# The first filter product of a graph convolution on row halves of TensorE

**Profile.** One profiled execution on the slowest core, in us unless ns is written; L12 is line 12 of the kernel. 1 busy time (PEld: TensorE's weight loads), 2 busy tenths in 40 slices (PEclk: granted clock), 3 DMA queues, 4 the chain that ended last, 5 costly groups with the idle time before them and its releaser, 6 DMA issues. The chain is left out here.

```text
span 3993.0 us, 40889 instructions
## 1 busy us (share of the span) xinstructions
PE 3380.4 (85%) x12635; PEld 1911.5 (48%) x12636; DVE 2308.6 (58%) x3331; ACT 1346.9 (34%) x2945; POOL 2040.3 (51%) x1879
## 2 busy tenths in 40 slices
PE   6888977999919999557598799999999972999994
PEld 6885433444405544334475344444444452445552
DVE  8862246999976777710323688888888842011111
ACT  0121103555510000211231577777777741000000
POOL 2777776777636777767677444444444402000002
PEclk9999988999959999769698899999999995999997
DMA  2002027888867777356211433333333306232422
GB/s 86 3 3 45 3 44 204 233 230 230 210 115 222 221 215 213 83 163 212 67 10 10 131 91 91 92 95 95 93 91 91 93 15 217 102 118 80 155 77 85
DMA packets 242715, 462.36 MB, mean 116 GB/s; under 512 B 104792, under 2 KB 115120, under 8 KB 242311
## 3 DMA queue, kind: packets, MB, share of 16 engines
q0 software_dynamic: 120000, 305.04, 29.5%
q1 hardware_dynamic: 120263, 151.20, 11.9%
q10 hardware_dynamic: 2304, 4.20, 0.3%
HBM read 410.92 MB, written 48.61 MB: 115 GB/s over the span
## 5 line engine op out<-in xcount | busy, mean ns | idle before, releaser
L2721 PE MATMUL edges_sum_p<-edges_msg,edges_hot 128*125 128x512 f32 x1408 | 618.9, 592 | 1.6 <-DVE all_XT L2589 1.6
L2529 POOL DMA_INDIRECT edges_rows_g<-T,edges_idx x352 | 436.4, 1240 | 151.9 <-issue 82.3
L170 POOL DMA_INDIRECT rec<-sent_recs,sent_place x330 | 403.1, 1221 | 193.5 <-issue 101.0
L170 POOL DMA_INDIRECT rec<-sent_recs,all_place x320 | 388.2, 1213 | 147.5 <-issue 107.6
L1417 POOL DMA_INDIRECT gat_xl<-XL,gat_recs x360 | 353.4, 982 | 181.9 <-issue 107.2
L1774 PE MATMUL sums_sum_p<-gat_xl,sums_hot 128*125 128x512 f32 x720 | 401.7, 651 | 40.5 <-issue 38.9
L2066 PE MATMUL moe_up_p<-moe_xt,moe_W 128*128 128x512 f32 (+10 forms) x1280 | 397.8, 473 | 6.8 <-DMA moe_W<-in_L_ffn_W 4.5
L2721 PEld LDWEIGHTS edges_sum_p<-edges_msg,edges_hot 128*125 128x125 f32 x1408 | 257.9, 188 | 300.3 <-issue 300.3
L2708 PE MATMUL edges_w_p<-filters_wf,edges_ht 128*128 128x512 f32 x704 | 321.6, 600 | 6.1 <-ACT edges_w_p L2657 6.1
L2066 PEld LDWEIGHTS moe_up_p<-moe_xt,moe_W 128*128 128x128 f32 x1280 | 241.0, 193 | 166.3 <-issue 91.5
L2645 ACT ACTIVATE edges_msg<-edges_msg,edges_recs 128x128 f32<-128x128 f32 x1056 | 317.8, 387 | 3.4 <-DVE edges_msg L2578 3.4
(11 more groups left out here) (476 smaller groups left out, 5917.5 us busy)
## 6 DMA issues: line engine op xcount, KB each, us to landing
moe_W<-in_L_ffn_W SPq DMA_DIRECT2D x16, 1024.0 KB, 8.3
moe_W<-in_L_ffn_w_gate SPq DMA_DIRECT2D x8, 2048.0 KB, 7.7
moe_W<-in_L_ffn_w_up SPq DMA_DIRECT2D x8, 2048.0 KB, 13.6
moe_W<-in_L_ffn_w_down SPq DMA_DIRECT2D x8, 2048.0 KB, 18.5
scores_rows_r<-scores_rows SPq DMA_DIRECT2D x15, 750.0 KB
moe_rows<-moe_zeros SPq DMA_DIRECT2D x1, 6400.0 KB
gat_xl<-XL,gat_recs POOLq DMA_INDIRECT x360, 3.8
edges_rows_g<-T,edges_idx POOLq DMA_INDIRECT x352, 3.6
```

The source lines that it names most:

```text
L170: self.nc.gpsimd.indirect_dma_start(out=self.dram[:, :], out_offset=IndirectOffsetOnAxis(ap=self.place[:, j:j + 1], axis=0), in_=self.recs ...
L2529: nc.gpsimd.indirect_dma_start(out=rows_g[:, b, q, :], out_offset=None, in_=table[:, :], in_offset=IndirectOffsetOnAxis(ap=idx[:, b, q:q + ...
L2721: last = nc.tensor.matmul(sum_p[0:TR, part * 512:(part + 1) * 512], hot[:, b, q], msg[:, b, q, F1 + part * 512:F1 + (part + 1) * 512], sta ...
```

**Old kernel.**

- time, median of 3: 3990.64 us
- profiled execution: 3994.82 us, span 3993.0 us
- PE busy in the span: 3380.4 us (85%)
- sums in `sum_p`, from first to last start: 2239.0 to 3225.5 us, 1408 passes
- busy in 2500 to 3000 us: PE 500.00, DVE 424.01, ACT 375.39, POOL 238.70 us
- granted TensorE clock there: 1.00

**Task.**

```python
def _L1_gnn_ref(x, idx_i, idx_j, f_ij, rcut_ij, r_ij, ..., Wf1, bf1, Wf2, bf2, ...):
    sj = xs[idx_j]                      # rows gathered by source node
    vj = xv[idx_j]
    u = r_ij / jnp.linalg.norm(r_ij, axis=-1, keepdims=True)
    ...
    h = shifted_softplus(f_ij @ Wf1 + bf1)          # f_ij: edges x 20, Wf1: 20 x 128
    W = (h @ Wf2 + bf2) * rcut_ij[:, None]          # the filters
    m_s = s2 * W[:, :2 * F]
    m_v = (v2.reshape(e, 2 * F, 3) * W[:, 2 * F:4 * F, None]).reshape(e, 6 * F)
    ...
    agg = jax.ops.segment_sum(x_ij, idx_i, num_segments=n)
```

**Change tried.** A record pair, 52 numbers, now stands at partitions 0 to 51 and another at 64 to 115 of `ft`. `wf1` holds two layouts of the weights instead of four. Each of the four products contracts 52 rows from partition 0 or 64, and the two halves write to two banks of `h_p`; the order alternates between halves. `fs` is cleared once and is 128 wide. The turned records lie in the second bank of `h_p`, so the turn waits until ScalarE has finished the group before.

```diff
--- before.py
+++ after.py
@@ -628,7 +628,7 @@
 
     def __init__(self, s, m, Wf1, bf1, Wf2, bf2):
         self.m, self.args = m, (Wf1, bf1, Wf2, bf2)
-        self.wf1 = s.sb("wf1", [P, Q, F1])
+        self.wf1 = s.sb("wf1", [P, 2, F1])
         self.wf2_in = s.sb("wf2_in", [P, 4 * F1])
         self.wf2 = s.sb("wf2", [P, 4, F1])
         self.bf1_c = s.sb("bf1_c", [P, 1])
@@ -644,8 +644,8 @@
         Wf1, bf1, Wf2, bf2 = self.args
         sp.wait_ge(self.wf1_zero, 1)
         for q in range(Q):
-            first = q * REC1 + REC1 - F_RBF
-            sp.dma_start(self.wf1[first:first + F_RBF, q], Wf1).then_inc(self.loaded, 16)
+            first = (q // 2) * (P // 2) + (q % 2) * REC1 + REC1 - F_RBF
+            sp.dma_start(self.wf1[first:first + F_RBF, q % 2], Wf1).then_inc(self.loaded, 16)
         sp.dma_start(self.wf2_in[:], Wf2[:, 0:4 * F1]).then_inc(self.loaded, 16)
         sp.dma_start(self.bf1_c[:], bf1.rearrange("(p o) -> p o", o=1)).then_inc(self.loaded, 16)
         sp.dma_start(self.bf2_in[:], bf2[0:4 * F1].unsqueeze(0).broadcast_to([P, 4 * F1])).then_inc(self.loaded, 16)
@@ -2484,16 +2484,18 @@
         rows_g = s.sb("rows_g", [P, 2, Q, D])
         hot = s.sb("hot", [P, 2, Q, TR])
         past = s.sem("past")
-        fs = s.sb("fs", [P, Q * REC1])
-        ft = s.sb("ft", [Q * REC1, P])
+        HALF, PAIR = P // 2, 2 * REC1
+        fs = s.sb("fs", [P, P])
+        ft = s.sb("ft", [P, P])
         ab = s.sb("ab", [P, Q * P])
         hx = s.sb("hx", [P, Q * P])
         ht = s.sb("ht", [P, Q * P])
         msg = s.sb("msg", [P, 2, Q, MW])
         dot = s.sb("dot", [P, Q, F1])
         vy = s.sb("vy", [P, Q, 3, F1])
-        f_p = s.ps("f_p")
-        h_p = s.ps("h_p")
+        h_p = s.ps("h_p", 2)
+        h_pair = h_p[:].rearrange("p (r c) -> p r c", r=2)[:, :, 0:2 * P]
+        f_p = h_p[:, 512 + 2 * P:512 + 3 * P]
         w_p = s.ps("w_p", 4)
         sum_p = s.ps("sum_p", 2)
         names = ("loaded0", "loaded", "idx_ready", "hot_made", "f_staged", "f_turned", "f_kept",
@@ -2502,6 +2504,7 @@
         S = {n: s.sem(n) for n in names}
         act_past = s.sem("act_past")
         bias_kept, made_past, w_cleared = s.sem("bias_kept"), s.sem("made_past"), s.sem("w_cleared")
+        fs_cleared = s.sem("fs_cleared")
         (loaded0, loaded, idx_ready, hot_made, f_staged, f_turned, f_kept, h_done, h_ln,
          h_made, w_done, c_made, b_made, vector_made, msg_made, summed, added, chain, used0, used1, aorder) = (S[n] for n in names)
         rows_used = [used0, used1]
@@ -2619,18 +2622,20 @@
 
                 def stage(i, c):
                     n, b, k = at(i, c)
-                    nc.scalar.copy(fs[:], recs[:, n, :]).then_inc(f_staged, 1)
+                    nc.scalar.copy(fs[:].rearrange("p (r c) -> p r c", r=2)[:, :, 0:PAIR],
+                                   recs[:, n, :].rearrange("p (r c) -> p r c", r=2)).then_inc(f_staged, 1)
 
                 def keep(i, c):
                     n, b, k = at(i, c)
                     act.wait_ge(f_turned, n + 1)
-                    nc.scalar.copy(ft[:], f_p[0:Q * REC1, 0:P]).then_inc(f_kept, 1)
+                    nc.scalar.copy(ft[:], f_p).then_inc(f_kept, 1)
 
                 def hidden(i, c):
                     n, b, k = at(i, c)
                     act.wait_ge(h_done, n + 1)
                     a = Order(act, aorder, n * 3)
-                    a.link(nc.scalar.activation(hx[:], h_p[:], ACT.Identity, bias=bf1_c[:, 0:1]))
+                    a.link(nc.scalar.activation(hx[:].rearrange("p (r c) -> p r c", r=2), h_pair, ACT.Identity,
+                                                bias=bf1_c[:, 0:1]))
                     a.link(nc.scalar.activation(ab[:], hx[:], ACT.Abs))
                     a.link(nc.scalar.activation(ab[:], ab[:], ACT.Exp, scale=-1.0))
                     nc.scalar.activation(ab[:], ab[:], ACT.Ln, bias=half[:, 0:1], scale=0.5).then_inc(h_ln, 1)
@@ -2668,6 +2673,8 @@
                     if next1:
                         vectors(i, c + 1)
 
+                nc.scalar.copy(fs[:], zeros[:, 0:P]).then_inc(fs_cleared, 1)
+                act.wait_ge(fs_cleared, 1)
                 act.wait_ge(loaded0, 16)
                 stage(0, 0)
                 keep(0, 0)
@@ -2687,16 +2694,22 @@
 
             @block.tensor
             def _(pe):
-                def turn(i, c):
+                def turn(i, c, past=True):
+
                     n, b, k = at(i, c)
+                    if past:
+                        pe.wait_ge(h_ln, n)
                     pe.wait_ge(f_staged, n + 1)
-                    nc.tensor.transpose(f_p[0:Q * REC1, 0:P], fs[:], m.ident[:]).then_inc(f_turned, 1)
+                    nc.tensor.transpose(f_p, fs[:], m.ident[:]).then_inc(f_turned, 1)
 
                 def hidden(i, c):
                     n, b, k = at(i, c)
                     pe.wait_ge(f_kept, n + 1)
-                    for q in range(Q):
-                        last = nc.tensor.matmul(h_p[:, q * P:(q + 1) * P], wf1[0:Q * REC1, q], ft[:], start=True, stop=True)
+                    for j in range(2):
+                        for r in range(2):
+                            rows = slice(r * HALF, r * HALF + PAIR)
+                            last = nc.tensor.matmul(h_p[:, r * 512 + j * P:r * 512 + (j + 1) * P], wf1[rows, j], ft[rows, :],
+                                                    start=True, stop=True)
                     last.then_inc(h_done, 1)
 
                 def filters(i, c):
@@ -2738,7 +2751,7 @@
                 for q in range(Q):
                     last = nc.tensor.matmul(w_p[:, q * 512:(q + 1) * 512], zeros[:, 0:P], zeros[:], start=True, stop=True)
                 last.then_inc(w_cleared, 1)
-                turn(0, 0)
+                turn(0, 0, past=False)
                 hidden(0, 0)
                 step(0, -1, now=False)
                 step(0, 0, first=True)
```

**Predicted.** TensorE was taken to bound the edges' stretch; its 28 us saving was limited by VectorE's waits to 24 us, less a little for the stretch's ends: 22 us, so 3969 us, range 3960 to 3998.

**After the run.** New time over old: 0.9982, so close to no change.

| | before | after |
|---|---|---|
| time, median of 20 runs each | 3990.51 us | 3983.98 us |
| ratio, 95% interval | | 0.9982 [0.9976, 0.9988] |
| profiled span | 3993.0 us | 3983.4 us |
| sums, start of first to start of last pass | 2239.0 to 3225.5, 986.5 us | 2235.7 to 3217.6, 981.9 us |

The kernel is 6.5 us faster, far less than the 22 us forecast. The stretch of the edges became 4.6 us shorter in the one profiled execution of each kernel. It also began 3.3 us earlier, but that start lies anywhere between 2234.4 and 2242.9 us in the kernels of this document, so it isn't put down to the change. The median measures the kernel, and the stretch shows the change's own share; the other 1.9 us are not explained.

What follows compares the result with a forecast made beforehand.

Steps and rivals of the forecast that it cites:

- TensorE sets the pace, 11.30 us a group: Second layer's edges: TensorE bounds the kernel, 512 edges every 11.30 us, 88 groups in some 990 us, passes without a gap.
- Eight slots of the first products become five: First products: only neighbouring passes on different halves run together, saving 3 x 0.107 = 0.32 us a group, 28 us over 88.
- The neighbours of the products stay as they are: TensorE's group of edges: what the change can remove is in the first products, eight passes in 0.89 us.
- the strongest way to the other side: Loads one after another win nothing; exposed load rests, about 0.1 us twice a group, give 4009 us; chance of slower 0.14.
- VectorE is nearly full and caps the gain at 24 us: Edges' stretch: VectorE's waits that a faster TensorE shortens are 0.54 us a pair of groups, 24 us over 44 pairs.
- The reading of the gap before its add: VectorE's add starts 0.66 us after the sums end, 0.88 after its last dot; read as the tile number's load, which stays.
- The shared bank, its wait and the wider copies cost nothing: Turn: the bank's wait for ScalarE's logarithm ends some 4 us ahead; copies keep element counts, 24 more fs columns are turned.
- loads of different halves might go one after the other: First products' weight loads, seven in 0.86 us: if different halves' loads stay sequential, nothing is won; chance of slower 0.14.

**Why the prediction was wrong.**

The kernel went from 3990.51 to 3983.98 us; I had forecast 3969 us, in a range from 3960 to 3998. The direction and the range held, the size did not: 6.5 us instead of 22. A change of 6.5 us is 0.16%, so it fell among the outcomes within 0.2%, to which I had given a chance of 0.24, and not among the faster ones with 0.62.

**The main cause: TensorE pays about 0.18 us each time it goes from whole rows to row halves or back, and the kernel now does so twice in every group of edges.** A slot, the time from one pass of 128 columns to the next, is 0.11 us. The change saved four slots (0.44 us) in every group; only 0.06 us a group arrived (11.25 instead of 11.31 us), 5 us over 88 groups, so two switches took 0.38 us. In the trace half of the loss stands in the neighbours of the products: from the turn to the first product 3.64 instead of 3.55 us, from the first sum to the next turn 6.97 instead of 6.87 us. The other half lies inside the products' own piece, 0.64 us where four slots fill 0.44. It was shown from both sides. Two extra products a group on row halves, put between whole-row work, cost 0.57 us a group (4033.38 us in all); the same two right beside the other products on halves cost 0.22 us (4007.63 us), so two switches are 0.35 us. The price of one is thus 0.17 to 0.19 us by these kernels. With all four products on one half, where nothing goes to and fro between halves, the same losses stayed: 3.64 and 6.97 us in the neighbours and 0.20 us inside the products' piece. And with whole rows put back, all else of the change kept, gain and loss both went, 11.31 us a group and 3988.37 us.

The Trainium skill states such a switch on its page "TensorEngine Tiling (Array Packing)", section "Key Properties": changing the tiling mode, not just the tile, drains TensorE. The traces here fit that: 0.52 us instead of 0.43 from the start of the last filter pass to the first product, and a first product pass of 0.37 us instead of 0.27 with its load no longer ahead of it. The size of the switch, about 0.18 us, is that of these runs.

Point by point:

- *TensorE sets the pace, 11.30 us a group.* Right. It was busy in 700.00 of 700 us before and after, and the group moved with its slots: four more passes in a row on whole rows added 0.44 us.
- *Eight slots of the first products become five, because the passes stay in order.* Mis-sized, and to the other side than the outcome: they became four, 0.44 us a group or 39 us gained, not 28. The passes began in pairs (two at 2718.87, then two more by 2719.10, by 2719.30 and by 2719.40). The 0.107 us that I took for a pass was a little low as well: eight passes in 0.89 us are 0.111 us each. Even with both products of the lower half asked for before both of the upper, four pairs and 11.25 us stayed, at 3985.40 us. With all four on the lower half the pairs were gone and the kernel took 4029.15 us.
- *The neighbours of the products stay as they are.* This is the step that failed. The sum had no term for the change between whole rows and halves; I put it only into the strongest way to the other side, at 0.1 us twice a group and with no gain beside it. It was 0.38 us a group, 33 us over 88 groups, taken from a gain of 39. The 0.1 us a switch of that rival was half of what a switch costs. I had seen only a load's rest in it; the runs show in all 0.17 to 0.19 us each.
- *VectorE is nearly full and caps the gain at 24 us.* Never tested: TensorE gained 5 us, far below the cap. What the trace does show is that VectorE's waits for the filters and for ScalarE hardly shrank, from 16.7 to 16.1 us in 700 us, so it had room for this gain. The reading of the gap before its add, as something that stays whatever TensorE does, fits: it was 0.88 and 1.29 us after the change, 0.87 and 1.3 before, while the time from the end of the sums to the add went from 0.66 to 0.47 us (2708.26 + 7.13 = 2715.39, the add at 2715.86). That it is the load of the tile's number wasn't tested.
- *The shared bank, its wait and the wider copies cost nothing.* Right: with whole rows put back but bank, wait and copies kept, the group took 11.31 us, that of before.
- *In the rival: loads of different halves might go one after the other.* They don't. The eight loads took 0.52 us where seven took 0.86 before, and began in pairs too. The Trainium skill has this on the page "TensorE: Matmul & The Clock Gate", Part 3, "The mechanism": tiles on different rows overlap their loads and products. The trace agrees: the two passes of a pair began within 0.01 us of each other, and so did their loads.

What stays open: how much of a switch is drain and how much is the load in the open. The rows suggest about 0.1 us each on either side of the products, but no run took one away alone. Open too are VectorE's cap and 1.9 us of the kernel's gain that lie outside the stretch of the edges.

**What to carry to other kernels.**

Packing short contractions side by side on the two row halves of TensorE halved their slots here, but the whole block pays some 0.18 us to enter and as much to leave. So count slots saved per block against that: here a block of four small products (0.44 us saved, 0.38 us paid) just about breaks even, and a block twice as long, such as two groups' products together, should keep most of the second half's gain (an estimate from these numbers, not run). Products on halves belong next to each other; two more beside the block cost 0.22 us, between whole-row work 0.57 us. Look for a mode's cost in the rows of its unchanged neighbours as well as in its own: here half of it stood in each, and none of it showed as idle time.

**What was unexpected of the hardware.**

- Products on different row halves paired up in either order asked for: with both products of one half first, the pairs remained and the group took 11.25 us both ways. Since one half alone has no pairs (0.44 us more a group), passes of the upper half must have begun ahead of some of the lower half that were asked for earlier. This is inferred: the rows don't name the half of a pass.
- With whole rows the first product's weight load started 0.43 us ahead of its own pass, while the last filter pass ran; on halves it started together with its pass, and all eight loads fit in 0.52 us.
